# Filter rounding moved to GpSimd, gauss and sine phases on pairs of tiles

## What was changed

The rounding of the filter goes from VectorE to GpSimd, which writes it as int32 into a new tile `near`. The comparison stays on VectorE, one step later than the rounding, and writes its result over `mag`. The gauss and sine phases take pairs of tiles: each ScalarE, VectorE and GpSimd operation is 1024 columns wide and covers two PSUM banks, so there are two pairs of banks in turn instead of four banks, and rings of 4 buffers of 1024 columns instead of 8 of 512. TensorE's instructions are the same in number and size, but the counts it signals and waits for are those of pairs. The step lists are new.

```diff
-    RING = 8
+    RING = 4
-        wgt = sb("wgt", [P, 4, 512])
+        near = sb("near", [P, 4, 512], I32)
-        ag = sb("ag", [P, 2 * TB, 512])
-        work = sb("work", [P, RING, 512])
-        sinb = sb("sinb", [P, RING, 512])
+        ag = sb("ag", [P, TB, S])
+        work = sb("work", [P, RING, S])
+        sinb = sb("sinb", [P, RING, S])
...
-        SCORE = [0, 1, 2, 5, 9, 12, 13, 18, 21, 23, 24, 27, 32, 34, 35, 40]
-        ABS, RND, FACT, FILT, BIAS = 1, 1, 2, 3, 4
-        EXP = [STEPS + o for o in [4, 5, 7, 8, 9, 11, 16, 18]]
-        GAUSS = [STEPS + o for o in [11, 12, 13, 15, 16, 17, 18, 19, 20, 21, 22, 23, 24, 25, 26, 27]]
-        SINE = [STEPS + o for o in [28, 29, 30, 31, 32, 33, 34, 35, 36, 37, 38, 39, 40, 41, 42, 43]]
-        AV = [STEPS + o for o in [33, 35, 36, 37, 38, 41, 42, 43, 47, 49, 51, 52, 54, 57, 58, 59]]
+        SCORE = [0, 1, 6, 8, 10, 13, 15, 18, 19, 21, 26, 28, 29, 33, 35, 38]
+        ABS, RND, KEEP, FACT, FILT, BIAS = 1, 1, 2, 3, 4, 6
+        EXP = [STEPS + o for o in [4, 5, 7, 8, 9, 13, 15, 16]]
+        GAUSS = [STEPS + o for o in [12, 13, 15, 17, 18, 20, 22, 26]]
+        SINE = [STEPS + o for o in [28, 30, 32, 35, 36, 39, 41, 43]]
+        AV = [STEPS + o for o in [34, 37, 39, 42, 49, 51, 53, 58]]
...
-        PROJ, VAL, EV = (20, 23), 28 + STEPS, 2
-        COS, MUL, RED, SIN, P3 = 1, 2, 3, 3, 4
+        PROJ, VAL, EV = (17, 23), 31 + STEPS, 2
+        COS, MUL, RED, SIN, P3 = 1, 1, 3, 3, 4
...
-        def turn_bank(k):
-            return banks[:, 3 + k % 4]
+        def turn_pair(k):
+            return banks[:, 3 + k % 2 * 2:5 + k % 2 * 2]
...
 # GpSimd
-                            nc.gpsimd.tensor_scalar(wgt[:, n % 4], wgt[:, n % 4], 1.0, PHI,
+                            nc.gpsimd.tensor_scalar(mag[:, n % 4], mag[:, n % 4], 1.0, PHI,
                                                     ALU.mult, ALU.add).then_inc(factor, 1)
+                        if a - RND in SCORE:
+                            n = SCORE.index(a - RND)
+                            held(pool, mags, NTILE * g + n + 1)
+                            held(pool, kept, NTILE * g + n - 3)
+                            nc.gpsimd.tensor_scalar(near[:, n % 4], mag[:, n % 4], 1.0 / 6.0, 1.0,
+                                                    ALU.add, ALU.mult).then_inc(rounded, 1)
 # ScalarE (Sin and Square likewise on pairs)
-                            wait(act, kept, NTILE * g + n - 3)
+                            wait(act, filtered, NTILE * g + n - 3)
                             nc.scalar.activation(mag[:, n % 4], score_bank(n), ACT.Abs).then_inc(mags, 1)
-                        if a - 1 in GAUSS and GAUSS.index(a - 1) % 2 == 1:
+                        if a - 1 in GAUSS:
                             d = GAUSS.index(a - 1)
-                            w = work[:, d % RING - 1:d % RING + 1]
-                            nc.scalar.activation(w, w, ACT.Exp, scale=-1.0 / PHI).then_inc(gauss, 1)
+                            nc.scalar.activation(work[:, d % RING], work[:, d % RING], ACT.Exp,
+                                                 scale=-1.0 / PHI).then_inc(gauss, 1)
 # VectorE
-                            nc.vector.tensor_tensor(work[:, k % RING], turn_bank(k), work[:, k % RING],
+                            nc.vector.tensor_tensor(pair(work[:, k % RING]), turn_pair(k), pair(work[:, k % RING]),
                                                     ALU.mult).then_inc(acd, 1)
...
-                            nc.vector.tensor_tensor(ag[:, d], turn_bank(d), work[:, d % RING],
+                            nc.vector.tensor_tensor(pair(ag[:, d]), turn_pair(d), pair(work[:, d % RING]),
                                                     ALU.mult).then_inc(agd, 1)
...
-                        if a - RND in SCORE:
-                            n = SCORE.index(a - RND)
-                            wait(dve, mags, NTILE * g + n + 1)
-                            wait(dve, filtered, NTILE * g + n - 3)
-                            nc.vector.tensor_scalar(wgt[:, n % 4], mag[:, n % 4], 1.0 / 6.0, ROUND,
-                                                    ALU.add, ALU.add).then_inc(rounded, 1)
+                        if a - KEEP in SCORE:
+                            n = SCORE.index(a - KEEP)
                             wait(dve, rounded, NTILE * g + n + 1)
-                            nc.vector.scalar_tensor_tensor(wgt[:, n % 4], wgt[:, n % 4], ROUND, mag[:, n % 4],
-                                                           ALU.subtract, ALU.is_gt).then_inc(kept, 1)
+                            nc.vector.scalar_tensor_tensor(mag[:, n % 4], near[:, n % 4], 1.0, mag[:, n % 4],
+                                                           ALU.mult, ALU.is_gt).then_inc(kept, 1)
 # TensorE
                         if a in GAUSS:
                             d = GAUSS.index(a)
-                            if d < 4:
-                                wait(pe, sined, NTILE * (g - 1) + 13 + d)
+                            if d < 2:
+                                wait(pe, sined, TB * (g - 1) + 7 + d)
                             else:
-                                wait(pe, agd, NTILE * g + d - 3)
-                            fill(g, p, turn_bank(d), d % TB, d // TB)
+                                wait(pe, agd, TB * g + d - 1)
+                            fill(g, p, d)
```

More of the change, by code:

```diff
@@ L253, in lattice @@
         acc = sb("acc", [P, 2, 512])
-        pair = sb("pair", [P, D])
+        stack = sb("stack", [P, D])
         vo = sb("vo", [P, TB, D])
         mag = sb("mag2", [P, 4, 512])
-        wgt = sb("wgt", [P, 4, 512])
+        near = sb("near", [P, 4, 512], I32)
         att = sb("att", [P, 2, TB, S])
         nturn = sb("nturn", [P, TB, S], BF16)
-        ag = sb("ag", [P, 2 * TB, 512])
-        work = sb("work", [P, RING, 512])
-        sinb = sb("sinb", [P, RING, 512])
+        ag = sb("ag", [P, TB, S])
+        work = sb("work", [P, RING, S])
+        sinb = sb("sinb", [P, RING, S])
         mx = sb("mx", [P, 2, 2 * TB])
@@ L280, in lattice @@
         NTILE = 2 * TB
[L281 removed]
+        NX = 2 * TB
+        HALF = TB // 2
         STEPS = 44
[L283 to L289 removed]
+        SCORE = [0, 1, 6, 8, 10, 13, 15, 18, 19, 21, 26, 28, 29, 33, 35, 38]
[4 more added lines that the diff above has]
+        AV = [STEPS + o for o in [34, 37, 39, 42, 49, 51, 53, 58]]
+        OUT = (AV[HALF - 1] + 1, AV[-1] + 1)
         FOLD, ADD = OUT[1] + 1, OUT[1] + 2
[L291 to L292 removed]
+        PROJ, VAL, EV = (17, 23), 31 + STEPS, 2
+        COS, MUL, RED, SIN, P3 = 1, 1, 3, 3, 4
         NORM, TURNS = 1, 3
@@ L322, in score_bank, with pair @@
             return banks[:, n % 3]
-        def turn_bank(k):
-            return banks[:, 3 + k % 4]
+        def turn_pair(k):
+            return banks[:, 3 + k % 2 * 2:5 + k % 2 * 2]
+        def pair(t):
+            return t.rearrange("p (c n) -> p c n", n=512)
         @block.sync
@@ L372, in _ @@
             pool.wait_ge(consts, 4)
-            nc.gpsimd.tensor_tensor(pair[:], ident[:, 0:D], ident[:, D:P], ALU.add).then_inc(consts, 1)
+            nc.gpsimd.tensor_tensor(stack[:], ident[:, 0:D], ident[:, D:P], ALU.add).then_inc(consts, 1)
             pool.wait_ge(consts, 5)
@@ L383, in iteration @@
                             k = SINE.index(a - P3)
-                            wait(pool, sined, NTILE * g + k + 1)
-                            wait(pool, agd, NTILE * (g + 1))
+                            wait(pool, sined, TB * g + k + 1)
+                            wait(pool, agd, TB * (g + 1))
                             nc.gpsimd.tensor_tensor(sinb[:, k % RING], sinb[:, k % RING], ag[:, k],
@@ L426, in iteration @@
                             wait(act, vald, g + 1)
-                            wait(act, av, NTILE * g)
+                            wait(act, av, TB * g)
                             nc.scalar.activation(vo[:], outp[:].rearrange("p (t d) -> p t d", d=D),
@@ L437, in iteration @@
                             k = SINE.index(a - COS)
-                            wait(act, xpose, NX * g + NTILE + k + 1)
+                            wait(act, xpose, NX * g + TB + k + 1)
                             if k < RING:
-                                wait(act, agd, NTILE * (g + 1) - RING + k + 1)
+                                wait(act, agd, TB * (g + 1) - RING + k + 1)
                             else:
-                                wait(act, av, NTILE * g + k - RING + 1)
-                            nc.scalar.activation(work[:, k % RING], turn_bank(k), ACT.Sin,
+                                wait(act, av, TB * g + k - RING + 1)
+                            nc.scalar.activation(pair(work[:, k % RING]), turn_pair(k), ACT.Sin,
                                                  bias=halfpi[:, 0:1], scale=-C2 / TURN).then_inc(cosd, 1)
@@ L448, in iteration @@
                             k = SINE.index(a - SIN)
-                            wait(act, nned, NTILE * g + k + 1)
```

(81 more changed lines are left out.)

4 lines of the change are left out of this document (2 added, 2 removed).

## What the kernel has to compute

```python
def qrt_damping(x):
    return jnp.sin(C1 * x) * jnp.exp(-(x * x) / PHI) + jnp.cos(C2 * x)

def ttt_filter(scores):
    int_scores = (jnp.abs(scores) * PHI_INT).astype(jnp.int32)
    mod9 = int_scores % 9
    chaos = (mod9 == 0) | (mod9 == 3) | (mod9 == 6)
    penalty = jnp.where(chaos, jnp.float32(PHI_INV), jnp.float32(1.0))
    return scores * penalty
...
scores = jnp.einsum('bhqd,bhkd->bhqk', q, k) / jnp.float32(math.sqrt(D_K))
scores = ttt_filter(scores)
attn = jax.nn.softmax(scores, axis=-1)
attn = attn * qrt_damping(attn)
ctx = jnp.einsum('bhqk,bhkd->bhqd', attn, v)
```

## Where the time went without the edit

| | before |
|---|---|
| time, median of 3 runs | 6459.75 us (6439.5 to 6466.89) |
| the profiled execution's own time | 6444.82 us |
| its span | 6443.1 us |
| busy, whole span: PE / DVE / ACT / POOL | 82% / 75% / 64% / 42% |
| busy, 1000 to 2000 us: PE / DVE / ACT / POOL | 80.7% / 86.0% / 77.8% / 53.2% |
| mean granted TensorE clock | 0.924 of full speed |

### One profiled run, no edit

One profiled execution on the slowest core, in us unless ns is written; L12 is line 12 of the kernel. 1 busy time (PEld: TensorE's weight loads), 2 busy tenths in 40 slices (PEclk: granted clock), 3 DMA queues, 4 the chain that ended last, 5 costly groups with the idle time before them and its releaser, 6 DMA issues. The chain is left out here.

```text
span 6443.1 us, 108774 instructions
## 1 busy us (share of the span) xinstructions
PE 5260.4 (82%) x28842; PEld 2987.5 (46%) x28905; DVE 4859.9 (75%) x9249; ACT 4099.4 (64%) x6858; POOL 2720.6 (42%) x2639
## 2 busy tenths in 40 slices
PE   2688878888878888878888878788886999997999
PEld 1344434443334444434444434444443677775777
DVE  2788888888888888888888888888886555555443
ACT  1677777777777777777787777777776222222222
POOL 3445555455555455555455555445554111000111
PEclk9799999999999999999999999999988898997999
DMA  1000000000000000000000000000000000000000
GB/s 16 10 10 9 8 8 7 8 11 7 8 8 7 9 9 7 8 8 7 8 11 7 8 8 7 8 11 8 8 7 10 1 1 1 1 1 13 6 4 6
DMA packets 34482, 48.31 MB, mean 7 GB/s; under 512 B 24473, under 2 KB 24537, under 8 KB 34010
## 3 DMA queue, kind: packets, MB, share of 16 engines
q1 hardware_dynamic: 31962, 43.49, 2.5%
q0 software_dynamic: 2048, 0.14, 0.1%
HBM read 39.40 MB, written 4.19 MB: 7 GB/s over the span
## 5 line engine op out<-in xcount | busy, mean ns | idle before, releaser
L580 PE MATMUL banks<-ident,att 128*128 128x128 f32 x8192 | 1299.6, 288 | 319.0 <-DVE ag L510 284.8
L620 PE MATMUL banks<-kT,qT 128*128 128x512 f32 x2048 | 1189.0, 666 | 312.1 <-DVE mx L543 310.7
L386 POOL TENSOR_TENSOR sinb<-sinb,ag 128x512 f32<-128x512 f32 x1024 | 1312.2, 1302 | 300.6 <-ACT sinb L451 300.3
L396 POOL TENSOR_SCALAR wgt<-wgt 128x512 f32<-128x512 f32 x1024 | 683.1, 667 | 1774.3 <-DVE wgt L534 1774.3
L580 PEld LDWEIGHTS banks<-ident,att 128*128 128x128 f32 x8192 | 944.0, 148 | 866.6 <-DVE ag L510 565.0
L531 DVE TENSOR_SCALAR wgt<-mag 128x512 f32<-128x512 f32 x1024 | 806.3, 787 | 468.0 <-ACT mag L469 465.6
L635 PE MATMUL outp<-work,vo 128*64 128x512 f32 x2048 | 1137.6, 656 | 0.0
L635 PE MATMUL outp<-sinb,vo 128*64 128x512 f32 x2048 | 1137.3, 656 | 0.0
L469 ACT ACTIVATE mag<-banks 128x512 f32<-128x512 f32 x1024 | 604.8, 596 | 379.4 <-PE banks L620 375.5
L451 ACT ACTIVATE sinb<-banks 128x512 f32<-128x512 f32 x1024 | 612.2, 599 | 353.5 <-PE banks L594 334.3
L534 DVE SCALAR_TENSOR_TENSOR wgt<-wgt,mag 128x512 f32<-128x512 f32 x1024 | 791.1, 773 | 35.1
(11 more groups left out here) (199 smaller groups left out, 6995.6 us busy)
## 6 DMA issues: line engine op xcount, KB each, us to landing
x<-xT_dram SPq DMA_DIRECT2D x128, 256.0 KB, 3.5
xT_dram<-xT SPq DMA_DIRECT2D x8, 256.0 KB, 2.9
out<-hres SPq DMA_DIRECT2D x8, 256.0 KB, 2.6
base<-in_L_tok_turns,idx POOLq DMA_INDIRECT x64
wqk<-in_L_attn_Wq SPq DMA_DIRECT2D x64, 16.0 KB
wqk<-in_L_attn_Wk SPq DMA_DIRECT2D x64, 16.0 KB
wqk<-in_L_attn_bq SPq DMA_DIRECT2D x64, 0.2 KB
wqk<-in_L_attn_bk SPq DMA_DIRECT2D x64, 0.2 KB
```

The source lines that it names most:

```text
L386: nc.gpsimd.tensor_tensor(sinb[:, k % RING], sinb[:, k % RING], ag[:, k], ALU.mult).then_inc(tmul, 1)
L396: nc.gpsimd.tensor_scalar(wgt[:, n % 4], wgt[:, n % 4], 1.0, PHI, ALU.mult, ALU.add).then_inc(factor, 1)
L580: mm = nc.tensor.matmul(bank[:, i * P:(i + 1) * P], att[:, p, 4 * half + i, kt * P:(kt + 1) * P], ident[:], is_transpose=True, start=(i == ...
L620: nc.tensor.matmul(score_bank(n), qT[:, p, (n // 2) * P:(n // 2 + 1) * P], kT[:, p, (n % 2) * 512:(n % 2 + 1) * 512], start=True, stop=Tru ...
```

## Forecast, written ahead of the run

The prediction took VectorE to bound the lattice part, with TensorE the next limit. Saving 4.2 us a head over 63 heads, 265 us, took 6459.75 us to about 6195 us, range 5990 to 6470 us.

## On the chip

Faster: a run takes 3.9% less time than it did.

The changed kernel took 6200.05 us (median of 4 runs, 6179.57 to 6224.2) against 6449.62 us of the kernel before in the same comparison. The ratio is 0.9613, with a 95% interval of 0.9569 to 0.9656: it is faster by 3.9%. The span of the profiled execution is 6177.8 us, and the mean granted clock of TensorE is 0.938.

The account below looks back on a forecast made before the run.

Parts of the forecast that it names:

- 70.2 us a head: Lattice part: forecast length of one head, down from 74.4 us, after 4.2 us of TensorE's waiting goes.
- its 61 us of work: Lattice part: TensorE's busy time a head (81%), forecast to stay unchanged and make TensorE the fullest engine.
- VectorE sets the rhythm: Lattice part: VectorE, fullest at 86% or 64 us a head, limits each head of 74.4 us; TensorE is next.
- Taking the roundings off VectorE frees 12.7 us a head, of which a third comes back: Filter: 16 roundings of 0.79 us leave VectorE; about a third of TensorE's waiting goes, 4.2 us a head.
- Pairing saves fixed overhead on VectorE and ScalarE: Paired tiles: overhead falls by 1 to 2 us on VectorE and 3 to 4 us on ScalarE a head.
- the coarser hand-over of two slots instead of four: Turn banks: each pair holds half, so TensorE runs only one pair ahead; not all 12.7 us come back.
- The strongest way to the other side: Turn banks: coarse slots cost TensorE net 2.4 us a head, 150 us, giving about 6610 us; chance of slower 0.21.

## Afterwards

### Why the prediction was right in the time and wrong in the reason

The predicted 6195 us stand beside 6200 us measured, and 70.2 us a head beside 69.8 us. The reason given for it fell, so the closeness is chance. The main cause of the gain is the new step lists with their offsets. With them alone, every operation and its engine as before (only the comparison's result goes over `mag`, as in the changed kernel), it took 6167 us, ratio 0.955 (0.951 to 0.960): that is more than the whole gain of the changed kernel, ratio 0.961 (0.957 to 0.966).

The parts of a head came out otherwise too. TensorE was to keep its 61 us of work and to lose 4.2 us of its waiting. Measured between 2000 and 3000 us, its work fell from 60.6 to 58.0 us a head (81.5% of 74.4, 83.1% of 69.8) and the rest, its idle time, from 13.8 to 11.8 us. The granted clock of that stretch rose from 0.92 to 0.95, which goes the same way as the shorter work. The gain does not rest on it: with the new lists alone the clock is 0.93, the work 59.9 us and the idle time 9.9 us a head.

**"VectorE sets the rhythm."** This step failed. It rested on VectorE being the fullest engine (86%) and on TensorE's waits ending on VectorE. With the new lists alone VectorE is 93% busy and the kernel is 4.5% faster, so at 86% it still had room. An engine can be the one that ends a wait because it got its own input late, or because its turn in the order came late. What held TensorE most plainly was the order: three scores in a row filled the three score banks, and TensorE stood up to 4.8 us once a head until the first came back through ScalarE, VectorE and GpSimd. That is as much as the whole gain of a head (74.4 to 69.8 us), but it is no single lever: the new score list alone removed that wait and took 6937 us, since TensorE then waited longer for the banks of the gauss and sine phases. The old score list with everything else new took 6725 us. Only both halves of the lists together gain.

**"Taking the roundings off VectorE frees 12.7 us a head, of which a third comes back."** VectorE did get lighter (77% busy, 53 us a head where 50 were forecast), but with single tiles and the new lists the move made the kernel slower, 6262 against 6167 us: VectorE then waited 768 us in 3600 us for GpSimd. With pairs the move made it faster, 6200 against 6269 us, and there the program of VectorE becomes shorter too, from 415 to 351 instructions a turn of the loop. That ends a stall: at 415, VectorE stood 1.7 us (42.6 us in 25 times) with nothing to wait for each time the loop jumped back. When waits that were already satisfied made the changed kernel's programs about as long as before (473 instructions on VectorE, 476 on ScalarE), it took 6306 us, so the shorter programs are worth up to 106 us, 63 of them as visible stalls of VectorE. The relief itself is thus not shown to be worth anything. Nor was all of the 12.7 us work: the shortest rounding of the kernel before took 0.41 us, the mean 0.79 us, and each of the 389 roundings over 0.5 us between 1000 and 4600 us began while GpSimd was at an operation (46 of the 385 shorter ones did too). By an estimate from the shortest, some 6 of the 12.7 us were waiting for GpSimd.

**"Pairing saves fixed overhead on VectorE and ScalarE."** The sizes were near, and somewhat too small. A square of 512 columns took 0.594 us and of 1024 columns 1.02 us, a product 0.68 and 1.21 us; over all such operations of a head the means give 2.4 us on VectorE (1 to 2 forecast) and 4.8 us on ScalarE (3 to 4 forecast). The effect was another: with rounding on VectorE and the new lists, pairs took 6269 us and single tiles 6167 us, so pairs cost 102 us. TensorE's waits for the banks of gauss and sine tiles were 526 us in 3600 us with pairs and 377 us with single tiles, which fits the coarser hand-over of two slots instead of four that the prediction named as a brake. With the rounding on GpSimd it is the other way round: single tiles took 6262 us and pairs 6200 us.

**"The strongest way to the other side"** (coarse slots and a GpSimd that is nearly full, 6610 us) named real costs. With the old lists the moves cost more than that: both took 7140 us, and the rounding move alone 6785 us. The prediction did not mention the lists and gave them no term of the sum. That was the missing term, and the largest.

The sum as the runs show it, each figure good to some 20 us: the new lists take 6450 us to 6167 us (-283), pairs take that to 6269 us (+102), and the rounding on GpSimd takes that to 6200 us (-69). In the other order the rounding on GpSimd takes 6167 us to 6262 us (+94), and pairs take that to 6200 us (-62). So the moves have no price each of its own: the same move of the rounding costs 94 us with single tiles and brings 69 us with pairs, 163 us apart. Only with both is VectorE's program short enough to lose its stall. That is 51 us by the stalls seen (30 of 1.7 us), and at most 106 us by the run with the lengthened programs, in which the added waits may cost something themselves. The rest of the 163 us stays open.

### What to carry to other kernels

When a change moves work and also rewrites the order of the work, treat the order as a change of its own: run it alone first, as here it carried more than the whole gain. An engine that is 86% busy and ends most waits is not yet the limit; look at what it waited for, at the turn it had in its own queue, and at how much of its busy time is above the shortest of the same instruction. In a loop whose body is some hundred instructions, count the instructions of each engine a turn, and look for idle time with nothing to wait for at the turn.

### What the runs showed of the hardware

Each time a loop jumps back, an engine can stall, and on VectorE this goes by the length of its program. VectorE and ScalarE stalled for 2.3 us each (56.3 / 25 and 57.2 / 25) with 482 and 455 instructions a turn; VectorE stalled at 415, 417 and 473, and at 351 it did not; ScalarE with 299 did not. ScalarE is not so plain: with 456 (the new lists alone) and 476 instructions (the changed kernel made longer) it has no idle time without a wait. The stall went together with transfers of the instruction queue: 3.05 MB with 482 and 455 instructions, 1.65 MB with 415 and 299, 0.40 MB with 351 and 299. The Trainium skill, in "Runtime: NRT & Kernel Launch" under "Instruction fetch mechanics", says that a taken branch to a target outside the pages at hand forces a fetch before the engine goes on. The traces agree for VectorE: where its stall is, the transfers are.

A comparison on VectorE was held by a product on GpSimd. The timeline of the changed kernel shows one:

```profile
2504.16 2.36 POOL L390 TENSOR_TENSOR sinb<-sinb,ag 128x1024 f32<-128x1024 f32 x1
2504.68 2.39 DVE L540 SCALAR_TENSOR_TENSOR mag<-near,mag 128x512 f32<-128x512 int32 x1
```

The comparison has a median of 0.692 us and took 2.39 us here, ending 0.55 us after the product that had begun before it; its mean over the kernel is 0.85 us. The Trainium skill, in "SBUF — State Buffer" under "SBUF: two separate sides", says that a VectorE operation with two inputs in SBUF and a GpSimd operation that reads SBUF take one port pair in turn, each for its whole duration. This row agrees, and so do the others: 77 of the changed kernel's 823 comparisons between 1000 and 4600 us took over 0.9 us, all 77 began while a product was running on GpSimd, and none of the other 746 did. So part of an engine's busy time can be waiting. These are the rounding of the kernel before and the comparison of the kernel with the new lists alone (shortest, median and longest in ns, first and last start):

```profile
L531 DVE TENSOR_SCALAR wgt<-mag x1024: 412/526/1532, 177.4 to 4888.7; 128x512 f32<-128x512 f32 x171
```

```profile
L531 DVE SCALAR_TENSOR_TENSOR mag<-near,mag x1024: 691/693/1814, 178.1 to 4613.7; 128x512 f32<-128x512 f32 x171
```

Their means are 0.79 and 1.05 us. Products of 2.5 us instead of 1.3 us make single holds longer (the longest comparison took 2.77 us after the change and 1.64 us before), and GpSimd's own queue too:

```profile
2530.05 2.86 POOL L390 TENSOR_TENSOR sinb<-sinb,ag 128x1024 f32<-128x1024 f32 x1
2532.99 1.20 POOL L400 TENSOR_SCALAR mag<-mag 128x512 f32<-128x512 f32 x2
...
2533.78 0.69 DVE L549 CUSTOM_DVE_ANT_0 att<-mag,banks 128x512 f32<-128x512 f32 x1 [3.09 <-POOL mag L400]
```

Two factors stand behind one product, VectorE idles 3.09 us for them, and TensorE stands 2.90 us before its next score.
